# Mixture-of-experts layer on eight cores: the second half of an expert's up weights goes through a second place and a masked copy

## What was changed

Chunks 6 and 7 are no longer asked for with the other ten. GpSimd instead asks for both in one transfer of 128 rows of 8192 elements into a second place, `wn`, at the end of each block's requests. Its index `pidx` names the next expert in the first block of an expert, and lies out of bounds in the other blocks. VectorE copies `wn` to its place in `w` in eight masked copies of 128x1024, in every block; the mask `first` is set where the following block begins an expert. `v_cp` counts the finished sets of copies, and the fourth gate-and-up product and GpSimd's next request wait for it. The places `hb`, `hbT` and `ys` of the routed stage are moved to make room for `wn`.

```diff
--- before.py
+++ after.py
@@ -23,7 +23,7 @@
 NTL = NB
 NTHR = -(-T // BLK)
 ROWS_A = NE * 6 * 128
-ROWS_B = NE * 6 * 128
+ROWS_B = NE * 4 * 128
 SKIP = 65536.0
 PAD = 8192
 SCALE = float(1.0 / np.sqrt(128.0))
@@ -72,10 +73,9 @@
 
     g, u = half(ins["L0_ffn_rg"]), half(ins["L0_ffn_rw1"])
     s["rwa"] = np.concatenate([g[:, 0], u[:, 0], g[:, 1]], axis=1).reshape(ROWS_A, 4096)
-    s["rw"] = np.concatenate(
-        [u[:, 1], ins["L0_ffn_rw2"].reshape(NE, 8, 128, 4, 512).transpose(0, 3, 2, 1, 4
-                                                                          ).reshape(NE, 4, 128, 4096)],
-        axis=1).reshape(ROWS_B, 4096)
+    s["rwu"] = u[:, 1].transpose(0, 2, 1, 3).reshape(NE * 128, 8192)
+    s["rw"] = ins["L0_ffn_rw2"].reshape(NE, 8, 128, 4, 512).transpose(0, 3, 2, 1, 4
+                                                                      ).reshape(ROWS_B, 4096)
     s["sw"] = chunks(ins["L0_ffn_sg"], ins["L0_ffn_sw1"], ins["L0_ffn_sw2"], NSH)
 
     s["sw2"] = np.ascontiguousarray(
@@ -260,9 +261,12 @@
         self.tb32 = at("tb32", E, 2048, F32, 96)
         self.w = at("w", W, 24 * 2048, BF16)
         self.xT = at("xT", L, 2 * DT * BLK, BF16)
-        self.hb = at("hb", L + 16 * K, 1024, BF16)
-        self.hbT = at("hbT", L + 18 * K, 1024, BF16)
-        self.ys = at("ys", L + 24 * K, 2 * D, F32)
+        self.hb = at("hb", L + 8 * K, 1024, BF16)
+        self.hbT = at("hbT", L + 10 * K, 1024, BF16)
+        self.wn = at("wn", L + 12 * K, 8192, BF16)
+        self.pidx = at("pidx", Z + 4 * K, NB + 1, U32)
+        self.first = at("first", Z + 4 * K + 512, NB, MASK)
+        self.ys = at("ys", L + 32 * K, 2 * D, F32)
         self.ds = at("ds", W, 4 * 8192, BF16)
         self.hT = [at("hT0", L + 48 * K, 8192, BF16), at("hT1", W + 64 * K, 8192, BF16)]
         self.yg = at("yg", L, 2 * 2 * D, F32)
@@ -948,20 +952,43 @@
         e.wait_ge(s.v_dp, 27)
         e.tensor_scalar(eb, eb, float(NE - 1), None, ALU.min).then_inc(s.v_dp, 1)
         e.wait_ge(s.v_dp, 28)
-        same, row = a[:, 64:64 + NB], a[:, 128:128 + NB]
+        same, row, rowd = a[:, 64:64 + NB], a[:, 128:128 + NB], a[:, 192:192 + NB]
         e.wait_ge(s.x1_out0, 128)
         e.wait_ge(s.x1_out1, 128)
-        e.tensor_tensor(same[:, 1:NB], eb[:, 1:NB], eb[:, 0:NB - 1], ALU.is_equal
-                        ).then_inc(s.v_dp, 1)
+        e.memset(same[:, 0:1], 0.0)
+        e.tensor_tensor(same[:, 1:NB], eb[:, 1:NB], eb[:, 0:NB - 1], ALU.is_equal)
+        e.tensor_scalar(rowd, eb, 512.0, None, ALU.mult).then_inc(s.v_dp, 1)
         e.tensor_scalar(row, eb, 768.0, None, ALU.mult).then_inc(s.v_dp, 1)
         e.wait_ge(s.v_dp, 30)
-        e.scalar_tensor_tensor(row[:, 1:NB], same[:, 1:NB], SKIP, row[:, 1:NB],
-                               ALU.mult, ALU.add).then_inc(s.v_dp, 1)
+        e.scalar_tensor_tensor(rowd, same, SKIP, rowd, ALU.mult, ALU.add)
+        e.scalar_tensor_tensor(row, same, SKIP, row, ALU.mult, ALU.add).then_inc(s.v_dp, 1)
         e.wait_ge(s.v_dp, 31)
-        e.tensor_tensor(self.widx.rearrange("p (j c) -> p j c", c=6),
-                        row.unsqueeze(2).broadcast_to([128, NB, 6]),
+        w3 = self.widx.rearrange("p (j c) -> p j c", c=10)
+        e.tensor_tensor(w3[:, :, 6:10], rowd.unsqueeze(2).broadcast_to([128, NB, 4]),
+                        self.ccol[:, 0:4].unsqueeze(1).broadcast_to([128, NB, 4]), ALU.add)
+        e.tensor_tensor(w3[:, :, 0:6], row.unsqueeze(2).broadcast_to([128, NB, 6]),
                         self.ccol.unsqueeze(1).broadcast_to([128, NB, 6]), ALU.add
                         ).then_inc(s.v_wi, 1)
+        ends = end.unsqueeze(1).broadcast_to([128, NB, 16])
+        e.wait_ge(s.v_wi, 1)
+        e.scalar_tensor_tensor(c3, c3, 1024.0, ends, ALU.mult, ALU.add).then_inc(s.v_wi, 1)
+        e.wait_ge(s.v_wi, 2)
+        e.tensor_reduce(rowd, c3, AXX, ALU.min).then_inc(s.v_wi, 1)
+        e.wait_ge(s.v_wi, 3)
+        e.tensor_tensor(c3, rowd.unsqueeze(2).broadcast_to([128, NB, 16]), ends, ALU.is_ge
+                        ).then_inc(s.v_wi, 1)
+        e.wait_ge(s.v_wi, 4)
+        e.reduce_sum(row, c3, AXX).then_inc(s.v_wi, 1)
+        e.wait_ge(s.v_wi, 5)
+        e.tensor_scalar(row, row, 128.0, None, ALU.mult).then_inc(s.v_wi, 1)
+        e.wait_ge(s.v_wi, 6)
+        e.scalar_tensor_tensor(row, same, SKIP, row, ALU.mult, ALU.add)
+        e.tensor_scalar(rowd, eb, 128.0, None, ALU.mult).then_inc(s.v_wi, 1)
+        e.wait_ge(s.v_wi, 7)
+        e.tensor_tensor(self.pidx[:, 0:1], rowd[:, 0:1], self.ccol[:, 0:1], ALU.add)
+        e.tensor_tensor(self.pidx[:, 1:NB + 1], row, self.ccol[:, 0:1].broadcast_to([128, NB]),
+                        ALU.add)
+        e.tensor_scalar(self.first, same, 0.0, None, ALU.is_equal).then_inc(s.v_wi, 1)
 
     def vector_rows(self, e):
 
@@ -1161,12 +1192,15 @@
                     e.wait_ge(s.v_sg, 64)
                     e.wait_ge(s.h_out0, 128)
                     e.wait_ge(s.h_out1, 128)
+                    e.wait_ge(s.v_wi, 8)
+                    self.gpsimd_next(e, 0, last_p)
+                k = c if c < 6 else c - 2
                 e.indirect_dma_start(
                     out=self.w[:, c * 4096:(c + 1) * 4096], out_offset=None,
                     in_=self.rwb if c < 6 else io["rw"],
                     in_offset=bass.IndirectOffsetOnAxis(
-                        ap=self.widx[:, b * 6 + c % 6:b * 6 + c % 6 + 1], axis=0),
-                    bounds_check=last_a, oob_is_err=False
+                        ap=self.widx[:, b * 10 + k:b * 10 + k + 1], axis=0),
+                    bounds_check=last_a if c < 6 else last_d, oob_is_err=False
                 ).then_inc(self.rw_in(c), 16)
             if b >= 1:
                 self.gpsimd_out(e, b - 1, last_y)
@@ -1174,7 +1208,17 @@
                 k = (b - (NB - 9)) // 2
                 e.dma_start(out=self.swb[k * 128:(k + 1) * 128, :],
                             in_=io["sw2"][k * 128:(k + 1) * 128, :]).then_inc(s.cs_out, 16)
+            if b + 1 < NB:
+                e.wait_ge(s.v_cp, b + 1)
+                self.gpsimd_next(e, b + 1, last_p)
         self.gpsimd_out(e, NB - 1, last_y)
+
+    def gpsimd_next(self, e, k, last):
+
+        e.indirect_dma_start(
+            out=self.wn, out_offset=None, in_=self.io["rwu"],
+            in_offset=bass.IndirectOffsetOnAxis(ap=self.pidx[:, k:k + 1], axis=0),
+            bounds_check=last, oob_is_err=False).then_inc(self.s.wn_in, 16)
 
     def gpsimd_rows(self, e, b, last):
         s = self.s
@@ -1239,8 +1283,10 @@
                          self.tb[:, kind * 1024 + hf * 512:kind * 1024 + (hf + 1) * 512],
                          start=True, stop=False)
                 for i in range(DT):
-                    if i % 8 == 0:
+                    if i % 8 == 0 and q < 3:
                         e.wait_ge(self.rw_in(2 * q + i // 8), 16 * (b + 1))
+                    if i == 0 and q == 3:
+                        e.wait_ge(s.v_cp, b + 1)
                     m = e.matmul(self.fps[q], self.xT[:, x0 + i * BLK:x0 + (i + 1) * BLK],
                                  self.w[:, q * 8192 + i * 512:q * 8192 + (i + 1) * 512],
                                  start=False, stop=(i == DT - 1))
@@ -1283,6 +1329,8 @@
         self.vector_expert(e, 0)
         self.vector_xT(e, 0, 0)
         self.vector_xT(e, 0, 1)
+        e.wait_ge(s.v_wi, 8)
+        self.vector_next(e, 0, 0, 8)
         for b in range(NB):
             for hf in range(2):
                 e.wait_ge(s.p_gu, 4 * b + 2 * hf + 2)
@@ -1305,9 +1353,27 @@
             if b >= 2:
                 e.wait_ge(self.y_out(b), 16 * (b // 2))
             for dc in (1, 3):
+                if b + 1 < NB:
+                    self.vector_next(e, b + 1, dc - 1, dc + 1)
                 e.wait_ge(s.p_d, 4 * b + dc + 1)
                 e.tensor_copy(self.ys[:, (b % 2) * D + dc * 512:(b % 2) * D + (dc + 1) * 512],
                               self.fps[5]).then_inc(s.v_ev, 1)
+            if b + 1 < NB:
+                self.vector_next(e, b + 1, 4, 8)
+
+    def vector_next(self, e, b, lo, hi):
+
+        s = self.s
+        if lo == 0:
+            e.wait_ge(s.wn_in, 16 * (b + 1))
+            if b >= 1:
+                e.wait_ge(s.p_gu, 4 * b)
+        for k in range(lo, hi):
+            i = e.copy_predicated(self.w[:, 6 * 4096 + k * 1024:6 * 4096 + (k + 1) * 1024],
+                                  self.first[:, b:b + 1].broadcast_to([128, 1024]),
+                                  self.wn[:, k * 1024:(k + 1) * 1024])
+        if hi == 8:
+            i.then_inc(s.v_cp, 1)
 
     def vector_expert(self, e, b):
 
```

More of the change, by code:

```diff
@@ L33 @@
 U32 = mybir.dt.uint32
+MASK = mybir.dt.uint16
 def prep_shared(ins):
@@ L128 @@
     ("rw", [ROWS_B, 4096], F32),
+    ("rwu", [NE * 128, 8192], F32),
     ("sw", [NSH * 24 * 128, 2048], F32),
@@ L162 @@
     "h_out0", "h_out1",
-    "cv_out", "cs_out", *[f"rw_in{i}" for i in range(12)], "rb_in", "v_tb",
```

(7 more changed lines are left out.)

## The program it belongs to

```python
B, S, D, F, E, SH, K = (2, 2048, 2048, 1024, 16, 2, 2)

def _experts_all(x, g, gb, w1, b1, w2, b2):
    y = jax.nn.gelu(jnp.einsum('bsd,edf->bsef', x, g) + gb, approximate=False)
    y = y * (jnp.einsum('bsd,edf->bsef', x, w1) + b1)
    return jnp.einsum('bsef,efd->bsed', y, w2) + b2

aff = jax.nn.sigmoid(jnp.einsum('bsd,de->bse', x, wa))
topk_p, topk_i = jax.lax.top_k(aff, K)
topk_p = topk_p / jnp.sum(topk_p, axis=-1, keepdims=True)
combine = jnp.sum(jax.nn.one_hot(topk_i, E, dtype=x.dtype) * topk_p[..., None], axis=2)
routed = jnp.einsum('bsed,bse->bsd', _experts_all(x, rg, rgb, rw1, rb1, rw2, rb2), combine)
shared = jnp.sum(_experts_all(x, sg, sgb, sw1, sb1, sw2, sb2), axis=2)
return x + shared + routed
```

## Where the time went without the edit

| | us |
|---|---|
| median of 3 runs | 3425.07 |
| lowest and highest | 3413.57, 3454.18 |
| profiled execution, its own time | 3426.64 |
| its span, slowest core (core 6) | 3425.1 |
| spans of the other cores | 3388.5 to 3420.9 |
| TensorE busy with matmuls in the span | 2916.0 (85%) |
| VectorE busy | 1122.2 (33%) |
| GpSimd busy | 852.3 (25%) |
| routed stage, 1640 to 3110: TensorE, VectorE, GpSimd busy | 1185.24, 226.84, 641.90 |
| routed stage: granted clock, DMA share | 0.91, 0.74 |

### One profiled run, no edit

One profiled execution on the slowest core, in us unless ns is written; L12 is line 12 of the kernel. 1 busy time (PEld: TensorE's weight loads), 2 busy tenths in 40 slices (PEclk: granted clock), 3 DMA queues, 4 the chain that ended last, 5 costly groups with the idle time before them and its releaser, 6 DMA issues.

```text
span 3425.1 us, 38494 instructions; the slowest of 8 cores (3388.5 to 3425.1 us)
## 1 busy us (share of the span) xinstructions
PE 2916.0 (85%) x13830; PEld 1307.9 (38%) x14086; DVE 1122.2 (33%) x1677; ACT 695.0 (20%) x882; POOL 852.3 (25%) x891
## 2 busy tenths in 40 slices
PE   6999978899989998989888978878885799779884
PEld 3444433344334443434334433333332344333331
DVE  6444455665445420211111111111110121114566
ACT  4222355675333300001000000000000000001111
POOL 0000100000000004001445534444442355431222
PEclk9999999999999999999999989889997899999997
DMA  8488799999556665978846597883799827788785
GB/s 231 73 111 114 114 134 108 110 110 115 146 163 167 168 130 77 131 141 190 230 110 194 147 203 202 203 194 78 190 242 220 196 61 165 152 197 281 280 294 197
DMA packets 140455, 562.57 MB, mean 164 GB/s; under 512 B 68572, under 2 KB 77020, under 8 KB 92224
## 3 DMA queue, kind: packets, MB, share of 16 engines
q0 software_dynamic: 110048, 400.67, 62.7%
q1 hardware_dynamic: 30224, 159.42, 13.5%
HBM read 1316.49 MB, written 208.71 MB: 445 GB/s over the span
## 4 chain that ended last, share of the span: by engine, by line
PE 52%; DMA 29%; DVE 9%; issue 5%; POOL 3%; ACT 2%; another core or an unknown queue 1%; SPq 0%; DVEq 0%; POOLq 0%; ACTq 0%
DMA w<-rw,widx 16%; PE f_ps L1244 12%; PE f_ps L1075 9%; PE qkv_ps L459 8%; PE f_ps L1259 6%; PE av_ps L580 3%; PE l_ps L578 3%; DMA yg<-y_scratch 3%; PE s_ps L566 3%; PE f_ps L642 3%; DMA x_scratch<-ao 3%; DMA w<-rwb_scratch,widx 3%; DVE rl L600 2%; DMA h_scratch<-hst 2%; DMA x_t<-x 1%
## 5 line engine op out<-in xcount | busy, mean ns | idle before, releaser
L1244 PE MATMUL f_ps<-w,xT 128*128 128x512 bf16 x2960 | 695.3, 388 | 60.3 <-DMA w<-rw,widx 36.7
L1259 PE MATMUL f_ps<-w,hbT 128*128 128x512 bf16 x1457 | 398.8, 435 | 200.2 <-DMA w<-rw,widx 170.7
L1075 PE MATMUL f_ps<-qT,ring 128*128 128x512 bf16 x2005 | 448.1, 383 | 30.7 <-DVE hst L1110 17.4
L1244 PEld LDWEIGHTS f_ps<-w,xT 128*128 128x128 bf16 x3008 | 296.6, 99 | 439.1 <-issue 103.7
L1164 POOL DMA_INDIRECT w<-rw,widx x282 | 279.4, 991 | 517.3 <-PE f_ps L1259 373.1
L1164 POOL DMA_INDIRECT w<-rwb_scratch,widx x282 | 281.2, 997 | 281.3 <-PE f_ps L1244 205.0
L1259 PEld LDWEIGHTS f_ps<-w,hbT 128*128 128x128 bf16 x1504 | 153.8, 106 | 425.7 <-issue 300.4
L591 ACT ACTIVATE PT<-s_ps 128x1024 bf16<-128x1024 f32 x272 | 278.5, 1024 | 162.4 <-PE s_ps L566 162.4
L1075 PEld LDWEIGHTS f_ps<-qT,ring 128*128 128x128 bf16 x2048 | 201.5, 99 | 275.4 <-issue 40.0
L1292 DVE TENSOR_TENSOR hb<-f_ps,gt 128x512 bf16<-128x512 f32 x94 | 65.0, 692 | 720.0 <-PE f_ps L1244 414.4
L459 PE MATMUL qkv_ps<-ln1T,wslot 128*128 128x512 bf16 x1255 | 275.1, 379 | 2.3 <-ACT vsb L384 0.9
(11 more groups left out here) (179 smaller groups left out, 2260.4 us busy)
## 6 DMA issues: line engine op xcount, KB each, us to landing
rwb_scratch<-rwa POOLq DMA_DIRECT2D x96, 1024.0 KB, 33.1
x_t<-x SPq DMA_DIRECT2D x32, 1024.0 KB, 10.4
yg<-y_scratch SPq DMA_DIRECT2D x16, 2048.0 KB, 13.4
ring<-sw POOLq DMA_DIRECT2D x32, 512.0 KB, 20.1
x_scratch<-ao SPq DMA_DIRECT2D x16, 1024.0 KB, 10.6
xe<-x_scratch SPq DMA_DIRECT2D x16, 1024.0 KB, 9.4
out<-o SPq DMA_DIRECT2D x16, 1024.0 KB, 4.8
wslot<-wq POOLq DMA_DIRECT2D x16, 512.0 KB, 7.7
```

The source lines that it names most:

```text
L1075: m = e.matmul(self.fps[2 + G % 4], w[:, i * 128:(i + 1) * 128], self.ln2T[:, i * T + tc * 512:i * T + (tc + 1) * 512], start=(i == 0), st ...
L1244: m = e.matmul(self.fps[q], self.xT[:, x0 + i * BLK:x0 + (i + 1) * BLK], self.w[:, q * 8192 + i * 512:q * 8192 + (i + 1) * 512], start=Fal ...
L1259: m = e.matmul(self.fps[4 + dc % 2], self.hbT[:, fg * 128:(fg + 1) * 128], self.w[:, (8 + dc) * 4096 + fg * 512: (8 + dc) * 4096 + (fg + 1 ...
```

## Measured

The kernel now needs 4.3% more time.

| | before | changed |
|---|---|---|
| median, us | 3425.07 | 3607.81 |
| lowest to highest of 5 runs | 3413.57 to 3454.18 | 3558.67 to 3731.84 |
| profiled execution, its own time | 3426.64 | 3558.67 |
| spans of cores 0 to 3 | 3404.0 to 3420.9 | 3498.0 to 3534.3 |
| spans of cores 4 to 7 | 3388.5 to 3425.1 | 3513.5 to 3557.1 |

The ratio is 1.0432, 95% interval [1.0367, 1.0496]: 4.3% slower, 148 us on 3425. In some runs of every kernel one half of the chip (cores 0 to 3 or 4 to 7) is some per cent slower at a lower granted clock; the ratios and the run times of the experiments leave these runs out, the medians do not, and the kernel with the moved wait had no others, so that it has no ratio.

What follows compares the result with a forecast made beforehand. Bound in turn by TensorE while an expert's weights stay and by the weight queue when the expert changes. 3425 + 82 + 22 - 12 = 3517 us, lowered to 3500 as some would hide; range 3430 to 3560.

Steps and rivals of the forecast that it cites:

- The same bytes must land before the same product; nothing is saved: At an expert change, the successor's transfer lands before down product 3; its 12.4 us only move behind the down chunks.
- 5.5 us more in each of 15 changes, 82 us: Per change: 3.1 us for two copies and an eviction before product 3, 2.4 us for GpSimd's later next burst.
- The price of the queue: Weight queue at a change: a float32 chunk costs a little over 6 us, chunks 6 and 7 some 12.4 us.
- Block 0 plus 22 us, the last expert minus 12: Block 0 waits for its second half and eight copies, 12.4 + 9.6 us; the last expert, without successor, returns 12.4.
- In blocks without a change the copies fit VectorE's idle time: In routed blocks that keep their expert, the masked copies fit VectorE's idle time; the sum gave them no term.
- the undiscounted sum: Whole kernel: 3425 + 82 + 22 - 12 = 3517 us, before the forecast was lowered to 3500.
- some of it will hide: Whole kernel: part of the added time would be hidden, so the forecast said 3500 us instead of 3517.
- The rival, that long rows move faster and half the saving stays (3332 us): At changes, successor lands well before product 3 could run; half of 12.4 us stays saved; faster by over 1%: 0.08.

Runs made afterwards that it cites:

- the kernel with the moved wait: Changed kernel with all eight masked copies, and the wait for the second place ahead of them, after the eviction of down product 3; median of six runs 3588.68 us.

## Review

### Why the prediction was right in direction and too small

**The main cause.** The prefetch hides nothing, and its hand-over costs. The second place is asked for behind the weights of the expert that has just begun, and VectorE waits for it in that same first block, ahead of the eviction of down product 1, whose PSUM place down product 3 needs. On core 6 product 3 waited 284.7 us in 19 blocks, where TensorE in the kernel before had waited 170.7 us for the down chunks and 36.7 for those of up. With the transfers of the next experts left out, and all copies and waits kept, the routed stage took 1400 us instead of 1575, and the kernel 3386 and 3394 us instead of 3559 and more. That is why nothing is gained. The loss comes from the hand-over and the waits that go with it. The mean core's stage became 110 us longer: 52 us in the blocks where an expert begins, 38 in those where none does and 26 in block 0, less 5.5 in the last. The masked copies make the larger part of it: with copies 16 wide the stage took 1502 us instead of 1575, and the ratio to the kernel before was 1.0217 instead of 1.0432, about 2.1% or 74 us. Block 0's 26 us are the wait for its own second half of up and for eight full-width copies, which the kernel with narrow copies kept; there it was 23 us longer.

**"The same bytes must land before the same product; nothing is saved": right.** The trace of the changed kernel has a 15.96 us wait exactly there, and blocks with a change of expert did not get shorter (41.9 us before, 45.1 after). With 16-wide copies they took 42.4 us: in these blocks a prefetch with a hand-over that costs next to nothing brings nothing either.

**"5.5 us more in each of 15 changes, 82 us": right in kind, a little too large.** Up to block 36, where no other transfer mixes in, a block with a change grew by 4.4 us (102 such blocks on eight cores), and by 1.3 with the narrow copies. So 3.1 of the 4.4 us are the copies', where the forecast gave them 4.8 of its 5.5. The copy's length was right (1.22 us, estimated at 1.2). The price of the queue was a little low: the prediction took the first two steps between down chunks, 5.97 and 6.19 us, and left out the third, 6.84 (2250.92 to 2257.76); two chunks at the mean of the three are 12.7 us instead of 12.4.

**"Block 0 plus 22 us, the last expert minus 12": right in kind.** Block 0 measured plus 26. The last block measured minus 21.5 on cores 4 and 5, where it is the last expert's first; on the other six the gain lies in an earlier block. The trace of core 6 shows both parts of block 0, eight copies after a wait and then the fourth gate-and-up product, and later the wait for the next expert's half:

```profile
1654.83 9.18 DVE L1372 COPY_PREDICATED w<-first,wn 128x1024 bf16<-128x1024 uint16 x8 [19.75 <-DMA wn<-rwu,pidx]
1664.15 6.36 PE L1290 MATMUL f_ps<-w,xT 128*128 128x512 bf16 x15 [15.84 <-DVE w L1372]
...
1695.96 2.36 DVE L1372 COPY_PREDICATED w<-first,wn 128x1024 bf16<-128x1024 uint16 x2 [20.16 <-DMA wn<-rwu,pidx]
```

**"In blocks without a change the copies fit VectorE's idle time", so they cost nothing: the step that failed.** These 29 blocks got 1.3 us longer in the mean, 38 us where the sum had none, and 65 and 62 us on cores 5 and 7, two of the three slowest. Two things are in it, each half of the 38.

- Near the end of the stage GpSimd also asks, every second block, for a copy of the shared experts' down weights. An empty request for the second place queues behind it, and VectorE waits for that too. From block 37 on this makes 19 us on the mean core, on both halves of the chip. Block 40 of core 6 moved no weights of its own and took 36.6 us, where it had 24.3 before:

```profile
2960.11 0.57 POOL L1209 DMA_DIRECT2D swb_scratch<-sw  x1
2961.13 1.04 POOL L1218 DMA_INDIRECT wn<-rwu,pidx  x1 [0.45 <-issue]
...
2985.16 2.36 DVE L1372 COPY_PREDICATED w<-first,wn 128x1024 bf16<-128x1024 uint16 x2 [12.05 <-DMA wn<-rwu,pidx]
```

- On one half of the chip, cores 4 to 7 in the profiled run, even the blocks up to 36 took 1 to 2 us more: 25.8 to 26.7 us, against 24.7 to 24.9 on the other half and 24.6 to 24.9 before. That is 36 us in the mean of these four cores and 1 us in that of the others. Here five such blocks of core 5 (blocks 30 to 34; stretch, its length, then busy time of TensorE, weight loads, VectorE, ScalarE, GpSimd, granted clock, DMA share, GB/s), before:

```profile
2586.84:2708.41 121.57, 116.30 (x621) 55.71 (x620) 24.21 (x45) 11.95 (x20) 69.45 (x71) 1.00 0.20 62
```

changed, and with 16-wide copies:

```profile
2727.12:2861.93 134.81, 121.91 (x622) 58.37 (x621) 70.19 (x85) 11.94 (x20) 89.36 (x66) 0.95 0.19 57
```

```profile
2676.10:2797.67 121.57, 116.30 (x621) 55.66 (x620) 27.71 (x85) 11.95 (x20) 65.01 (x66) 1.00 0.20 62
```

VectorE is busy 70 of 135 us there, so it has room; it is TensorE that is later, at a clock of 0.95 instead of 1.00. With narrow copies the five blocks are back at 121.57 us to the hundredth. The same full-width copies added to the kernel before leave these blocks alone (24.5 to 24.8 us, ratio of that kernel 1.0107), and so do copies of other data; a spare destination in the changed kernel does not help. So full-width copies are needed for it, and something else of the change, perhaps that the fourth gate-and-up product and GpSimd wait for them; which part was not separated, and the cause of this half of the 38 us stays open.

**Why the range missed.** The mean core went up by 110 us in the stage; the undiscounted sum had 92. But the metric is the slowest core, and the longer blocks sit on the cores of one half: core 5 took 140 us more in the stage and core 4 129, core 6 only 93. Core 5's 140 us are 24 of block 0, 73 of the changes, 65 of the blocks without one and 22 given back in the last, so the term put at nothing, 65 us there, is more than the 48 us by which the sum of 92 fell short of 140. The ratio gives 3573 us, 13 over the upper end of 3560. I had also taken 17 us off the sum because "some of it will hide"; on the mean core none did.

**The rival, that long rows move faster and half the saving stays (3332 us), fell:** the transfer of the second place took 14.0 us in the mean of 128, not less than the 12.4 of two single chunks, and in the change of core 6 followed in the traces it landed 17.76 us after VectorE began to wait for it.

### What to carry to other kernels

A prefetch moves work off the path only if nothing waits for it until the work that it should hide behind is over: ask in which iteration its index becomes live, what stands ahead of it in the queue, and where the first engine waits for it. A wait that is in the program in every iteration is paid in every iteration, as an empty transfer too is done only after those ahead of it (here waits of 7.04 and 12.05 us for transfers that moved nothing). Price the hand-over copy at full width in each iteration, since a mask saves nothing, and look at who waits for it, not only at whether its engine has room.

### What the runs showed of the hardware

- GpSimd's requests of indirect transfers grow while VectorE makes full-width masked copies: 0.99 to 1.01 us in the kernel before, 1.3 us in the mean for the down chunks and 1.9 for the output rows in the changed kernel, 2.78 for the token rows with the copies added to the kernel before; with 16-wide copies 0.99 to 1.10 again. The Trainium skill (SBUF — State Buffer, section "SBUF: two separate sides") says that VectorE and GpSimd share a pair of ports as an exclusive lock, and that GpSimd cannot write descriptors while a VectorE instruction in a two-port mode holds it. The traces agree that requests are held up, by up to 2.4 us (the longest took 3.38); whether the masked copy holds this lock no run here shows.
- A masked 128x1024 bf16 copy takes 1.22 us, and a 128x16 one about 0.17 (the mean of 376, with eight full ones, is 193 ns); the time is the same with the mask set or not. A plain copy of the same size in the same kernel (the transposed tokens, from PSUM without a mask) takes 0.69.
- In the blocks that became longer on one half of the chip, the results of the fourth gate-and-up product come late although its instructions were issued in time, and the clock falls right after. Of the blocks without a change up to 36, VectorE's product with them began over 2 us after the last weight load in 14 of 22 on core 5 and 15 of 23 on core 7, in 5 and 6 on cores 4 and 6, and in none on cores 0 to 3 or on any core of the kernel before or of that with narrow copies, where it is 0.7 to 1.1 us. With the copies to a spare place, on the other chip, it was cores 1 and 3. TensorE's wait for that product of VectorE on core 5, before, changed and with narrow copies:

```profile
PE f_ps L1216 <- DVE hb L1292: 23.9, 45, 0.9
PE f_ps L1260 <- DVE hb L1340: 82.9, 42, 3.5
PE f_ps L1260 <- DVE hb L1340: 24.4, 46, 1.1
```

  Three stretches of core 5 of the changed kernel; the last matmuls of the fourth product were issued by 2583.4, VectorE's product with them started at 2586.10:

```profile
2576.00:2583.40 7.40, 7.40 (x36) 3.31 (x35) 0.69 (x1) 0.60 (x1) 5.80 (x6) 1.00 0.20 56
2583.40:2586.80 3.40, 0.83 (x13) 0.65 (x11) 0.70 (x2) 0.00 (x0) 0.14 (x1) 0.99 0.02 0
2586.80:2590.20 3.40, 2.96 (x16) 1.78 (x17) 2.96 (x6) 0.00 (x0) 0.97 (x1) 0.50 0.00 0
```

  The stretch with the late results has the full clock (2.4 GHz), the next one half of it (1.2 GHz). The fall follows the pause; what causes the pause stays open.
